# Images loaded on two queues, keys split out of PSUM, and half of the projections moved into the attention slots

## Chip, cores and metric

One Trainium2 chip, 8 cores, each with a slice of the queries and its own copy of the weights. The time is device microseconds of the slowest core. Nothing is exchanged between cores. TensorE is PE in the rows, VectorE DVE, ScalarE ACT, GpSimd POOL, SyncE SP.

## What is computed

The batch has four images with a text each. An image gives 196 patches, a text 512 tokens; with one class token each sequence has 709 places of 128 features. Cut to what matters here:

```
h = concat([class, patches @ W.T + b], 1) + pos;  h = concat([h, text], 1)   # (4, 709, 128)
n1 = layernorm(h)
q, k, v = split(n1 @ w_qkv + b_qkv), 8 heads of 16
att = softmax(q @ k.T / 4 + bias[head, i, j]) @ v
x = layernorm(n1 + att @ w_out + b_out);  x = layernorm(x + gelu(x @ w_mlp1) @ w_mlp2)
h = h + x
y = h + sum over the top 2 of 8 experts of weight * LSTM over the four images
```

## The kernel before

**Two phases.** front_phase (L377 to L920) makes tokens, norms, projections and attention and half of the closing layers; expert_phase (L923 on) runs the eight LSTM experts and the rest. A core handles NQ = 90 query places but needs keys and values of all 709. Each engine has its own program, written in the order in which it runs, and waits on semaphores; every order below is the order of the code.

**Loads.** All images go through SP's queue (L470 to L481): the token weights (296 KB), for each image b the patches in two transfers (574 and 90 KB) and the text (384 KB), then the bias (1994 KB), the closing weights (head_sum, w_out, b_v, w_mlp1, w_mlp2, router_w, pick, iota, 841 KB) and Wo, b, bo (540 KB). The keys' stacks (16 transfers of 178 KB, four an image) are issued behind them, and Wi and Wh (2048 KB each) last. ScalarE's queue (L502 to L509) has pos and add (192 KB each), ident (64), cols (4.5), rows (388), head_of (2), w_qkv (192) and w_q (128).

**Front of an image b.** TensorE's embed(b) (L790, 30 products at L797) makes tokens in PSUM; VectorE's sum_tokens(b) adds pos and takes the norm's statistics, with text_stats(b) for the text tiles; POOL's norm_terms(b) makes rstd and shift; apply(b) normalises four tiles on ScalarE (L541) and three on VectorE (L707). TensorE turns seven tiles (turn_normed, L809), ScalarE copies them to xT (L516), and project_qkv(b) (L812) makes keys (L817, L818), queries (L820) and values (L826). ScalarE adds the bias of keys and queries (L524, L526) and copies values (L531). VectorE's split_keys(b) casts keys and queries to a rounded upper part (L717, L718) and subtracts for the lower part (L720, L721). SP moves both parts side by side into the tile kS (L487), and POOL's spread_queries(b) (L620) lays the queries out by head. TensorE's order is: embed 0, 1, 2, turn 0, embed 3, project 0, turn 1, turn 2, project 1, turn 3, project 2, scores of slot 0, project 3.

**Attention slots.** There are N = 24 slots, six for each image; three (a group gi) share a half of the heads. In slot n TensorE runs scores(n+1) (four products, L849), then turn(n-2) (six transposes in two halves, L861, the first copied by ScalarE at L564, the second by VectorE at L760), and every third slot values (48 small products, L875) and later sums (L884). VectorE's bias_logits(n) (L730) reads the scores of a slot and ScalarE's exp follows (L581). Scores have two buffers in banks 0 to 3: scores(n) waits for biased(n-2). Turned tiles use banks 4 and 5, values and sums bank 6, and closing work of images 0 and 1 bank 7 from slot 17 on.

The two loops that the change reaches into:

```
for n in range(N + TURN_LAG + 2):          # TensorE, TURN_LAG = 2
    if n + 1 < N: scores(n + 1)
    ...
    if TURN_LAG <= n < N + TURN_LAG: turn(n - TURN_LAG)
    ...
for n in range(N + TURN_LAG + 3):          # VectorE
    if late: copy_turned(n - TURN_LAG - 1)
    if 1 <= n < N: bias_logits(n)
    if TURN_LAG + 1 <= n <= N + TURN_LAG and not late: copy_turned(n - TURN_LAG - 1)
```

## Time and profile before

| | us |
|---|---|
| median of 3 runs | 200.21 (200.19 to 202.12) |
| profiled execution, its own time | 200.87 |
| its span on core 1, the slowest | 199.1 |
| spans of the eight cores | 194.2 to 199.1 |
| TensorE busy | 166.0 (83%) |
| VectorE, ScalarE, POOL busy | 129.3, 114.8, 77.9 |

All rows are of core 1 in that one execution. Times count from the start of its span. A row of the timeline has start, duration of the group, engine, line, operation, output and inputs, count, and in brackets the idle time before it and what ended it.

### The profile page before, as it was taken

The page shows a single profiled execution, that of the slowest core. Times are in us where ns is not written, and L with a number is a line of the kernel's source. Part 1 is how long each engine was busy: PE and PEld are TensorE (multiplying, and loading weights), DVE is VectorE, ACT ScalarE, POOL GpSimd, SP SyncE. Part 2 cuts the span into 40 slices and gives each one's busy share as a digit, 9 for nine tenths or more (in the row PEclk, how much of TensorE's full clock was granted, in tenths as well). Part 3 has the DMA queues.
Part 4 walks back from the last instruction along what each step waited for, and adds up shares of the span by engine and source line. Part 5 has one row for each costly group of instructions (what it writes and reads, how often), then busy time and mean ns, then how long its engine had stood idle before and what let it go on. Part 6 is the DMA issues. An engine that isn't in the chain of part 4 may idle for free. (4 is left out here: it accounts for less than half of the span.)

```text
span 199.1 us, 4399 instructions; the slowest of 8 cores (194.2 to 199.1 us)
## 1 busy us (share of the span) xinstructions
PE 166.0 (83%) x1503; PEld 148.6 (75%) x1503; DVE 129.3 (65%) x445; ACT 114.8 (58%) x308; POOL 77.9 (39%) x164
## 2 busy tenths in 40 slices
PE   0097879771969999999985999789799999999993
PEld 0096879561758888878864899679599889999991
DVE  5011995951498888887658722876938799965433
ACT  0200076951277776758860598837457787756561
POOL 0100478961550431114113242573733554435231
PEclk9999999999799999999999558999969999999999
DMA  6999999995569940000000000000000000000000
GB/s 162 211 198 317 315 220 195 213 197 124 151 174 372 309 140 5 3 0 3 0 0 3 0 3 0 3 0 3 0 0 0 3 2 13 0 3 9 0 3 20
DMA packets 6453, 16.81 MB, mean 84 GB/s; under 512 B 1655, under 2 KB 3335, under 8 KB 6055
## 3 DMA queue, kind: packets, MB, share of 16 engines
q1 hardware_dynamic: 5279, 15.34, 29.5%
q10 hardware_dynamic: 1152, 1.19, 2.7%
q8 instruction: 12, 0.20, 0.4%
q14 instruction: 10, 0.08, 0.1%
HBM read 13.44 MB, written 0.18 MB: 68 GB/s over the span
## 5 line engine op out<-in xcount | busy, mean ns | idle before, releaser
L1047 ACT ACTIVATE e_gate<-ps,k_b 128x181 f32<-128x181 f32 (+3 forms) x120 | 38.9, 377 | 18.2 <-PE ps L1246 17.0
L1246 PE MATMUL ps<-k_n2T,k_Wi 128*128 128x90 f32 (+1 forms) x240 | 45.2, 288 | 0.0
L1246 PEld LDWEIGHTS ps<-k_n2T,k_Wi 128*128 128x128 f32 x240 | 41.7, 212 | 0.2
L1245 PE MATMUL ps<-e_start,k_Wh 128*128 128x181 f32 (+1 forms) x128 | 34.3, 351 | 2.6 <-DVE e_start L1151 2.6
L797 PE MATMUL ps<-f_w_tok,f_shared 128*128 128x128 f32 (+5 forms) x120 | 16.4, 301 | 12.4 <-DMA f_shared<-in_patches 12.4
L797 PEld LDWEIGHTS ps<-f_w_tok,f_shared 128*128 128x128 f32 (+5 forms) x120 | 15.6, 185 | 12.8 <-issue 10.3
L1106 POOL TENSOR_TENSOR e_ig<-e_gate 128x181 f32<-128x181 f32 (+2 forms) x24 | 11.5, 478 | 34.3 <-ACT e_gate L1047 34.3
L1245 PEld LDWEIGHTS ps<-e_start,k_Wh 128*128 128x128 f32 x128 | 20.1, 198 | 5.1 <-DVE e_start L1151 3.3
L849 PE MATMUL ps<-f_kS,f_q_hi 128*120 128x512 f32 (+1 forms) x48 | 17.9, 374 | 6.2 <-DMA f_kS<-f_k_lo 4.6
L581 ACT ACTIVATE f_logits<-f_logits,f_top 120x709 f32<-120x709 f32 x18 | 15.9, 887 | 8.7 <-DVE f_top L730 8.7
L541 ACT ACTIVATE k_Wi<-k_Wh,f_shift,f_rstd 128x128 f32<-128x128 f32 x16 | 6.6, 486 | 20.9 <-POOL f_shift L634 20.9
L730 DVE CUSTOM_DVE_ANT_0 f_logits<-ps,f_bias 120x709 f32<-120x709 f32 x18 | 15.8, 892 | 3.6 <-issue 3.6
L861 PE MATMUL ps<-k_ident,f_logits 120*128 120x120 f32 x108 | 14.4, 268 | 1.4 <-ACT f_shared L564 1.0
L760 DVE COPY f_shared<-ps 128x360 f32<-128x360 f32 x24 | 12.7, 529 | 4.1 <-PE ps L861 4.0
L849 PEld LDWEIGHTS ps<-f_kS,f_q_hi 128*120 128x120 f32 x48 | 9.0, 187 | 8.5 <-issue 4.8
L849 PE MATMUL ps<-f_kS,f_q_lo 128*120 128x512 f32 (+1 forms) x48 | 14.7, 339 | 0.0
L462 POOL TENSOR_TENSOR f_oT<-f_oT,f_inv 128x90 f32<-128x90 f32 x7 | 2.5, 363 | 27.4 <-DVE f_inv L766 27.4
L1263 PE MATMUL ps<-k_Wo,e_hs 128*90 128x128 f32 x64 | 12.1, 280 | 1.1 <-POOL e_hs L1115 1.0
L861 PEld LDWEIGHTS ps<-k_ident,f_logits 120*128 120x128 f32 x108 | 11.2, 141 | 2.2 <-ACT f_logits L581 0.9
L699 DVE BATCH_NORM_STATS2 f_stats<-k_Wh 128x6 f32<-128x128 f32 x16 | 3.5, 279 | 14.2 <-DMA k_Wh<-in_text 14.1
L1245 PE MATMUL ps<-e_state,k_Wh 128*128 128x90 f32 x64 | 12.1, 271 | 0.0
L564 ACT ACTIVATE f_shared<-ps 128x360 f32<-128x360 f32 x24 | 11.1, 464 | 1.2 <-PE ps L861 0.9
(157 smaller groups left out, 363.8 us busy)
## 6 DMA issues: line engine op xcount, KB each, us to landing
f_shared<-in_patches SPq DMA_DIRECT2D x4, 574.0 KB, 13.7
k_Wi<-in_Wi SPq DMA_DIRECT2D x1, 2048.0 KB, 8.9
k_Wh<-in_Wh SPq DMA_DIRECT2D x1, 2048.0 KB, 15.2
f_bias<-in_bias SPq DMA_DIRECT2D x1, 1994.1 KB, 27.5
k_Wh<-in_text SPq DMA_DIRECT2D x4, 384.0 KB, 16.1
f_kS<-f_shared SPq DMA_DIRECT2D x8, 177.5 KB, 4.2
f_kS<-f_k_lo SPq DMA_DIRECT2D x8, 177.5 KB, 4.4
k_w_mlp<-in_w_mlp SPq DMA_DIRECT2D x2, 256.0 KB, 20.0
```

The source lines that it names most:

```text
L564: act.activation(probs_at(n, 0), turned_at(0), ACT.Copy).then_inc(S["turned_act"], 1)
L581: act.activation(logits_at(n)[:, 0:T], logits_at(n)[:, 0:T], ACT.Exp, bias=s["top"][:, n:n + 1], scale=-1.0).then_inc(S["exp_done"], 1)
L730: dve.tensor_tensor_reduce(logits_at(n)[:, 0:T], scores_at(n)[:, 0:T], s["bias"][:, n % RT, :], -1.0, HIGHEST, ALU.add, ALU.min, s["top"][ ...
L760: dve.tensor_copy(probs_at(n, 1), turned_at(1)).then_inc(S["turned_dve"], 1)
L797: ins = pe.matmul(tokens_bank(b)[0:m, t * HID:(t + 1) * HID], patches[0:rows, b, k, first:first + m], w_tok[0:rows, k, :], start=k == 0, s ...
L849: ins = pe.matmul(scores_at(n)[:, x:y], q, s["kS"][:, g, b, x:y], start=part == "q_hi", stop=part == "q_lo")
L861: ins = pe.transpose(turned_at(half)[:, t, :], logits_at(n)[:, k0:k0 + P], keep["ident"][0:ROWS, 0:ROWS])
L1047: act.activation(gate(u, g), gate_psum(u, g), ACT.Tanh if g == GG else ACT.Sigmoid, bias=keep["b"][:, UNITS[u][1], g:g + 1]).then_inc(S["g ...
L1106: pool.tensor_tensor(s["ig"][:, rank(u) % 2, 0:WIDTH[st]], gate(u, IG), gate(u, GG), ALU.mult).then_inc(S["ig_ready"], 1)
L1245: pe.matmul(out, keep["Wh"][:, e, cols], begin(u, H), start=True, stop=False)
L1246: ins = pe.matmul(out[:, 0:x.shape[1]], keep["Wi"][:, e, cols], x, start=st == 0, stop=True)
L1263: ins = pe.matmul(y, s["hs"][:, e, st, :], keep["Wo"][:, e, :], start=False, stop=e == E - 1)
```

## The change

**Loads.** ScalarE's queue has pos and add, then images 1 and 3 (text ahead of patches). SP's queue has the token weights, image 0, ident, w_qkv, w_q, cols, head_of, image 2 (text ahead of patches) and rows. Behind the stacks of keys 0 comes the bias in six transfers, one a slot, each with its semaphore; behind the stacks of keys 1 the closing weights; behind those of keys 2 Wo, b and bo; then keys 3. kS, v, q_hi and q_lo shrink from four images to a ring of three, and k_hi gets a tile of its own.

**Keys.** ScalarE writes the upper parts k_hi and qT_hi straight from PSUM, with the bias; VectorE makes the lower parts from PSUM in one instruction each (PSUM + bias - upper part). The casts are gone.

**Projections.** Images 0 and 1 are projected ahead of the attention (keep_dense, low_dense, project_dense). TensorE's order is embed 0, 1, 2, turn 0, project 0, turn 1, embed 3, project 1, scores 0. Images 2 and 3 are cut into six pieces each, one a slot in slots 0 to 11: two of transposes (4 and 3 tiles), keys 0 to 511, keys 512 to 709 with the queries, values of 4 tiles and of 2. TensorE runs piece n between scores(n+1) and turn(n-2); ScalarE reads it behind exp(n); VectorE makes the lower parts behind its copy in slot n. Pieces 1 and 3 use bank 6, the others bank 7. Wi and Wh are issued when all pieces are made.

**Others.** POOL spreads queries 2 ahead of and queries 3 behind the normalising of groups 0 and 1 and prepares the closing work earlier. The waits for all closing weights ahead of the attention are gone from ScalarE, VectorE and TensorE; sums(0) has one.

```diff
         @block.sync
...
+            load_image(sp, 0)
+            sp.dma_start(keep["ident"][:], d["ident"]).then_inc(S["ident_in"], 16)
+            sp.dma_start(s["w_qkv"][:], d["w_qkv"]).then_inc(S["qkv_in"], 16)
+            sp.dma_start(s["w_q"][:], d["w_q"]).then_inc(S["qkv_in"], 16)
+            sp.dma_start(keep["cols"][:], d["cols"]).then_inc(S["cols_in"], 16)
+            sp.dma_start(s["head_of"][:], d["head_of"]).then_inc(S["heads_in"], 16)
+            load_image(sp, 2)
+            sp.dma_start(keep["rows"][:], every_partition(d["rows"], ROWS_N)).then_inc(S["rows_in"], 16)
...
+            stack_keys(0)
+            for i in range(RT):
+                sp.dma_start(s["bias"][:, i, :], d["bias"][:, i, :]).then_inc(bias_in[i], 16)
+            stack_keys(1)
...
         @block.scalar
...
+            load_image(act, 1)
+            load_image(act, 3)
...
+            def read_piece(f):
+                b, kind = piece(f)
+                bank = piece_bank(f)
+                act.wait_ge(S["piece_psum"], f + 1)
+                if kind == TURN_A:
+                    act.activation(xT[:, b % 2, 0:BANK], bank, ACT.Copy).then_inc(S["piece_copied"], 1)
...
+                elif kind == KEYS_A:
+                    keep_keys(b, bank, 0, BANK).then_inc(S["piece_copied"], 1)
+                elif kind == KEYS_B:
+                    keep_keys(b, bank[:, 0:TE - BANK], BANK, TE).then_inc(S["k_hi_ready"], 1)
+                    keep_queries(b, bank, 2 * P).then_inc(S["piece_copied"], 1)
...
             apply(0)
-            act.wait_ge(S["vectors_in"], 64)
+            copy_tokens(0)
             apply(1)
-            copy_tokens(0)
+            act.wait_ge(S["cols_in"], 16)
+            keep_dense(0)
+            copy_tokens(1)
+            copy_values(0)
             apply(2)
...
+            keep_dense(1)
+            copy_values(1)
             apply(3)
...
+                if n < PIECES_N:
+                    read_piece(n)
                 if n >= G_TILES + TURN_LAG + 1 and (n - TURN_LAG - 1) % G_TILES == 0:
                     copy_out((n - TURN_LAG - 1) // G_TILES - 1)
...
         @block.vector
...
+            def low_keys(b, bank, x, y):
+
+                if b >= 2 and x == 0:
+                    dve.wait_ge(stacked[b % 2], STACKS)
+                return dve.scalar_tensor_tensor(s["k_lo"][:, b % 2, x:y], bank, keep["cols"][:, C_BK:C_BK + 1],
+                                                s["k_hi"][:, b % 2, x:y].bitcast(F32), ALU.add, ALU.subtract)
...
             apply(1)
+            dve.wait_ge(S["cols_in"], 16)
+            low_dense(0)
+            apply(2)
             text_stats(3)
             sum_tokens(3)
+            low_dense(1)
             dve.memset(logits_at(LOGIT_BUFS - 1)[:, T:TPAD], 0.0).then_inc(S["padded"], 1)
...
             apply(3)
...
-                if 1 <= n < N:
+                if n < N:
                     bias_logits(n)
                 if TURN_LAG + 1 <= n <= N + TURN_LAG and not late:
                     copy_turned(n - TURN_LAG - 1)
+                if n < PIECES_N:
+                    low_piece(n)
...
         @block.tensor
...
+            for b in range(3):
+                embed(b)
+            turn_dense(0)
+            project_dense(0)
+            turn_dense(1)
+            embed(3)
+            project_dense(1)
+            scores(0)
             for n in range(N + TURN_LAG + 2):
                 if n + 1 < N:
                     scores(n + 1)
+                if n < PIECES_N:
+                    project_piece(n)
```

## Rows read from the trace of the kernel before

**Rows 1.** Waits of TensorE over the span: total us, times, longest.

```profile
PE ps L797 <- DMA f_shared<-in_patches: 12.4, 3, 10.3
PE ps L849 <- DMA f_kS<-f_k_lo: 4.6, 1, 4.6
```

**Rows 2.** Windows: length, busy us (count) of each engine, granted clock, DMA.

```profile
50.00:51.00 1.00, 1.00 (x4) 0.75 (x4) 1.00 (x4) 0.00 (x0) 0.00 (x0) 0.50 0.16 39
...
52.00:53.00 1.00, 1.00 (x7) 0.77 (x5) 0.00 (x0) 0.00 (x0) 1.00 (x2) 0.77 0.59 133
...
60.00:65.00 5.00, 5.00 (x80) 4.42 (x78) 3.73 (x11) 3.77 (x7) 0.00 (x0) 1.00 1.00 367
```

**Rows 3.** Timeline of TensorE in the attention slots.

```profile
58.28 0.78 PE L861 MATMUL ps<-k_ident,f_logits 120*128 120x120 f32 x6
...
58.83 0.47 PE L849 MATMUL ps<-f_kS,f_q_hi 128*120 128x512 f32 x1
...
59.72 0.81 PE L861 MATMUL ps<-k_ident,f_logits 120*128 120x120 f32 x6
...
68.44 1.14 PE L875 MATMUL ps<-f_shared,f_v 128*32 128x90 f32 x48
...
73.84 1.14 PE L875 MATMUL ps<-f_shared,f_v 128*32 128x90 f32 x48
```

**Rows 4.** Groups of the page: count, busy us, mean ns, idle before.

```profile
L581 ACT ACTIVATE f_logits<-f_logits,f_top 120x709 f32<-120x709 f32 x18 | 15.9, 887 | 8.7 <-DVE f_top L730 8.7
...
L730 DVE CUSTOM_DVE_ANT_0 f_logits<-ps,f_bias 120x709 f32<-120x709 f32 x18 | 15.8, 892 | 3.6 <-issue 3.6
```

**Rows 5.** Timeline of TensorE: projections of an image.

```profile
30.57 1.02 PE L817 MATMUL ps<-k_Wi,f_w_qkv 128*128 128x512 f32 x2
...
31.77 0.57 PE L820 MATMUL ps<-k_Wi,f_w_q 128*128 128x90 f32 x4
...
32.18 1.53 PE L826 MATMUL ps<-f_w_qkv,k_Wi 128*128 128x128 f32 x12
...
37.07 0.50 PE L818 MATMUL ps<-k_Wi,f_w_qkv 128*128 128x198 f32 x2
```

**Rows 6.** Timeline of ScalarE and VectorE: reads of the projections, and apply.

```profile
29.05 0.89 ACT L516 ACTIVATE k_Wi<-ps 128x896 f32<-128x896 f32 x1
...
31.72 1.65 ACT L541 ACTIVATE k_Wi<-k_Wh,f_shift,f_rstd 128x128 f32<-128x128 f32 x4 [1.78 <-POOL f_shift L634]
...
50.12 0.89 DVE L721 TENSOR_TENSOR f_k_lo<-f_shared 128x710 fp32r<-128x710 f32 x1
...
53.30 0.56 ACT L524 ACTIVATE f_shared<-ps,k_cols 128x90 f32<-128x90 f32 x2 [7.95 <-PE ps L820]
...
53.75 0.85 ACT L526 ACTIVATE f_shared<-ps,k_cols 128x710 f32<-128x710 f32 x1
```

**Rows 7.** DMA: rate in 40 slices of the span, and landings, min/median/max or median.

```profile
GB/s 162 211 198 317 315 220 195 213 197 124 151 174 372 309 140 5 3 0 3 0 0 3 0 3 0 3 0 3 0 0 0 3 2 13 0 3 9 0 3 20
...
k_Wh<-in_Wh SPq DMA_DIRECT2D x1, 2048.0 KB, 15.2
...
DMA to landing us min/median/max: 2.7/4.2/11.9
```

**Rows 8.** Timeline of TensorE: embed 0 and 2, transposes of image 0.

```profile
10.32 5.75 PE L797 MATMUL ps<-f_w_tok,f_shared 128*128 128x128 f32 x30 [10.32 <-DMA f_shared<-in_patches]
...
21.68 3.57 PE L797 MATMUL ps<-f_w_tok,f_shared 128*128 128x128 f32 x30 [0.69 <-DMA f_shared<-in_patches]
...
26.47 0.96 PE L809 MATMUL ps<-k_ident,k_Wi 128*128 128x128 f32 x7 [1.22 <-ACT k_Wi L541]
```

**Rows 9.** Timeline of VectorE and POOL around a spread of queries.

```profile
29.79 1.49 POOL L121 TENSOR_TENSOR f_rstd<-f_veps,f_minus_half 128x7 f32<-128x7 f32 x1
...
36.39 4.09 DVE L707 TENSOR_SCALAR k_Wi<-k_Wh,f_mom,f_rstd 128x128 f32<-128x128 f32 x3
...
37.15 1.39 POOL L620 TENSOR_TENSOR f_q_hi<-f_qT_hi,f_head_of 128x720 fp32r<-128x720 f32 x1
```

More of the change, by code:

```diff
@@ L57 @@
 STEPS = B
+RING = 3
 EPS = 1e-5
@@ L402, in front_phase @@
         text_in = tuple(S[f"text_in{b}"] for b in range(B))
+        bias_in = tuple(S[f"bias_in{i}"] for i in range(RT))
         stacked = (S["stacked0"], S["stacked1"])
@@ new lines, in stack_keys @@
+            def stack_keys(b):
+                if b >= RING:
+                    sp.wait_ge(S["s_psum"], RT * (b - RING + 1))
+                for part, (src, ready) in enumerate(((s["k_hi"], S["k_hi_ready"]), (s["k_lo"], S["k_lo_ready"]))):
+                    sp.wait_ge(ready, b + 1)
+                    for g in range(GROUPS):
+                        sp.dma_start(s["kS"][part * GD:(part + 1) * GD, g, b % RING, :].bitcast(F32),
+                                     src[g * GD:(g + 1) * GD, b % 2, :].bitcast(F32)).then_inc(stacked[b % 2], 16)
@@ L543, in apply, with keep_queries, keep_keys @@
                 ins.then_inc(S["normed_act"], 1)
+            def keep_queries(b, bank, first):
+                if b >= 2:
+                    act.wait_ge(S["q_spread"], b - 1)
+                for g in range(GROUPS):
+                    ins = act.activation(s["qT_hi"][:, b % 2, g, :], bank[:, first + g * P:first + g * P + NQ], ACT.Identity,
+                                         bias=keep["cols"][:, C_BQ + g:C_BQ + g + 1])
+                return ins
+            def keep_keys(b, bank, x, y):
+                if b >= 2 and x == 0:
+                    act.wait_ge(stacked[b % 2], STACKS)
+                return act.activation(s["k_hi"][:, b % 2, x:y], bank, ACT.Identity, bias=keep["cols"][:, C_BK:C_BK + 1])
@@ L570, in copy_out @@
                 act.activation(s["oT"][:, gi % 2, :], values_psum, ACT.Copy).then_inc(S["oT_ready"], 1)
-            act.wait_ge(loads["closing"], 16 * 8)
             for n in range(N + TURN_LAG + 2):
@@ L664, in _ @@
                     pool.wait_ge(S["bo_step"], 2 * part + 2)
-            prepare_closing(pool, keep, c, C)
-            for gi in range(1, 4):
+            for gi in range(2, 4):
                 normalise(pool, gi)
@@ L785, in _ @@
                     third_residual(dve, keep, c, C, 0)
+            dve.wait_ge(loads["closing"], 16 * 8)
             normalise(dve, B * GROUPS - 1)
@@ L799, in embed, with turn_normed, keys, queries @@
                 ins.then_inc(S["tokens_psum"], 1)
-            def turn_normed(b):
+            def turn_normed(b, bank, x, y):
+                for t in range(x, y):
+                    ins = pe.transpose(bank[:, (t - x) * P:(t - x + 1) * P], n1[:, b % 2, t, :], keep["ident"][:])
+                return ins
+            def keys(b, bank, x, y):
+                return pe.matmul(bank[:, 0:y - x], s["w_qkv"][:, HID:2 * HID], xT[:, b % 2, x:y], start=True, stop=True)
+            def queries(b, bank, first):
+                for g in range(GROUPS):
+                    ins = pe.matmul(bank[:, first + g * P:first + g * P + NQ], s["w_q"][:, g, :], xT[:, b % 2, TPAD:TPAD + NQ],
+                                    start=True, stop=True)
+                return ins
@@ L1335, in build @@
         C = semaphores(nc, ctx, CLOSING_SEMS, "c_")
-        loads = semaphores(nc, ctx, "bias closing outputs experts", "l_")
+        loads = semaphores(nc, ctx, "closing outputs experts", "l_")
         ps = ctx.enter_context(nc.psum_tensor("ps", [P, 8 * BANK], F32))
```

291 lines of the change are left out of this document (164 added, 127 removed).

## The prediction

> **What bounds the kernel now.** I read the waits of TensorE first [rows 1]: 12.4 us for the images' patches, three times, and 4.6 us once in front of the first attention scores, for the stacked keys of image 0, whose four small transfers queue behind the loads. The windows [rows 2] show what that second wait does: TensorE has idled 4.6 us up to 49.1, and the granted clock is 0.50 (1.2 GHz) in 50 to 51 and 0.77, on its way back to 1.00, in 52 to 53. Later, in 60 to 65, TensorE is busy 5.00 of 5.00 at 1.00. Then the timeline of TensorE in the attention [rows 3]: the transposes of tile 0 start at 58.28, scores at 58.83, the next transposes at 59.72. So scores cost 0.89 and transposes 0.55, with nothing between them, and the value products come every 5.41 us (68.44, 73.84), three slots apart. 3 x 1.44 plus 1.1 for the values is 5.4: in the slots TensorE has no air. ScalarE's exp and VectorE's bias_logits take 0.89 each [rows 4]; with one copy each of half a microsecond both keep pace. So the front is bound by loads and handovers up to 58.28, and the slots by TensorE; I found nothing behind them that moves of itself, so a shift of the slots is a shift of the end.
>
> **What the change takes away.** Two of four dense projections leave the front, each of transposes 0.96 [rows 8], keys 1.02 + 0.50, queries 0.57, values 1.53: 4.6 us of TensorE [rows 5]. The wait for the stacked keys goes, as their transfers no longer stand behind bias and closing weights, and with it the half clock after it. VectorE's two casts per image go; ScalarE writes the upper part from PSUM and VectorE subtracts once (about as long as the 0.90 of the old subtraction [rows 6]). The bias comes in six pieces behind the first stacks, when the queue is empty; I count it at nothing, since the first needs 332 KB (under 2 us at the 200 GB/s of [rows 7]) and VectorE is some 8 us away from it. If that cover went, slot 0 would wait for it. The expert weights are issued after slot 11 instead of at 57.8. They landed 15.2 us after issue [rows 7], so at about 92, and the expert phase starts near 109: hidden by 17 us. Closing weights land near 55 and their first reader is in slot 6, near 65. POOL's reordered work costs nothing in the slots: two spreads of 2.8 us beside an engine that idles there.
>
> **What is late next: image 2.** TensorE's order is still embed 0, 1, 2 and only then the transposes of image 0. Before, patches of image 2 landed at 21.7, where embed 2 began on them [rows 8]. Bytes up to there: 3056 KB on SP's queue and 1163 KB on ScalarE's, 4.2 MB in about 19.4 us of transfer. After, patches 2 stand on SP's queue behind 1734 KB of weights and image 0 and text 2, with 2480 KB of images on the other queue beside them: 5262 KB. By landed bytes alone (217 KB per us) that is 26.5; by the moved bytes of the profile, which reach 5.39 MB near 23 [rows 7], it is 23. The queues seem to share by packet (tiny loads of cols and ident held ScalarE's queue as long as large ones), and two loads of tiny packets, some 2 us, now stand ahead of text 2. I take 25.0 and keep 22 to 27. Patches 0 stay near 10.5, patches 1 come near 15. Then embed 0 runs 10.5 to 16.3 (5.75 as before), embed 1 to 19.9 (3.57 [rows 8]), and TensorE idles 5.1 us. As in [rows 2] a gap of that size brings the half clock; about 3.4 us passed at it there, so 1.7 us is lost: embed 2 takes 5.3 and ends at 30.3. The gap of 0.69 us before embed 2 cost nothing [rows 8].
>
> The Trainium skill, "DMA: Bandwidth & Descriptors", section "Issuing engines are not separate DMA queues", says that loads started by two engines interleave on the same 16 DMA engines and save only issue time. By that rule, which the sum above has not used, patches 2 would be later in the same measure as bytes were put ahead of them. The trace is of two minds: with both queues at work it moved 198 to 211 GB/s and then 317, with one alone 195 to 220 [rows 7].
>
> **The chain from 30.3.** Transposes 0 to 31.25 (before they began at 26.47 [rows 8], so 3.8 us late). Copy 0.89, keys and queries 1.9: 34.05. ScalarE keeps keys 0.85 and queries 0.56 [rows 6]: 35.5. VectorE's lower parts, 0.4 + 0.9: 36.8. From there POOL spreads the queries 2 x 1.39: 39.6, and the stacks, whose last is issued at 37.4, land 2.7 later (the shortest landing of theirs, the last of [rows 7]): 40.1. TensorE meanwhile: values 0 to 35.45, transposes 1 to 36.45, embed 3 to 40.0, keys, queries and values of image 1 to 43.3. So neither spread nor stacks are waited for. VectorE has apply 2 at 36.8 beside POOL's spread: the same three instructions took 4.09 us beside the same spread before [rows 9], against 0.8 to 1.0 otherwise. So they end near 40.2. Text statistics and token sums of image 3 follow (0.87 + 0.75 + 1.3): 43.15. POOL's terms, of which 1.49 is the power [rows 9], to 45.3; ScalarE's apply 3, 1.65 [rows 6]: 46.95. VectorE: lower parts 1 to 44.65, apply 3 to 46.4, a cast, bias of slot 0 to 47.5. Behind it ScalarE: exp 0 0.89, copy of piece 0 0.6, exp 1 0.89, copy of piece 1 0.5: 50.4. Piece 2 (keys, 1.02) needs both copies: 51.5. The transposes of slot 0 end at 52.1, against 58.83: 6.7 us earlier.
>
> **The slots.** Nine pieces follow (3 to 11): 0.50 + 0.57 + 1.53 for image 2, 4.6 for image 3, 7.2 us, all on TensorE, which has no air [rows 3]. To this come new waits. A piece of keys stands behind its slot's scores; ScalarE reads it only after that slot's exp, and VectorE's lower part waits for ScalarE, with the next bias_logits, and behind it the copy of transposed tiles, queued behind the wait. In slot 3 ScalarE has exp until 54.6 and the reads of keys and queries until 55.6; VectorE's lower parts end at 56.3, bias_logits 4 at 57.1 and its copy at 57.7. TensorE, through with scores 5, piece 4 and the first half of the transposes at 56.8, needs that copy for the second half and waits 0.9 us. For image 3 there is a slack of a value product (1.1) and no such wait. ScalarE's copy_out, now behind a read of a piece, holds the sums by 0.3 and 0.65. Bounds: 0 where TensorE's longer slots hide all, 4 us where both key pieces cost 2 us each. I take 1.9. So from the end of the first transposes to the value product of group 2 it is 15.0 (73.84 - 58.83) + 7.2 + 1.9 = 24.1: that product starts at 76.2 against 73.84, 2.4 us later. From slot 12 on nothing is changed but the ring of three, whose waits are for tiles six slots back.
>
> The sum: -6.7 + 7.2 + 1.9 = +2.4 us. The profiled execution took 200.87 us (span 199.1 and 1.8 around it), so 203.3; it lies 0.66 above the median of the runs, 200.21, and on that scale the forecast is 202.6 us.
>
> The Trainium skill, "SBUF — State Buffer", section "Who interferes with whom", has the port pair of VectorE and GpSimd as an exclusive lock for instructions like apply's, and leaves VectorE's reads of PSUM out of it. By that rule the spreads of images 2 and 3 in the slots cost VectorE nothing, as assumed. The 4.09 us in [rows 9] agree with the first half.
>
> **Rivals.** (1) Patches 2 come in time. If they land at 22.0, the gap is 2.1 us, the clock stays up and embed 2 ends at 25.6, 4.7 us before the forecast's 30.3: 2.4 - 4.7 = -2.3, 197.9 us. For it: in [rows 7] moved bytes run ahead of landings, as the bias flowed beside the images, which it no longer can. Against it: the tiny loads ahead, and SP's share of the engines. It decides at about 23.5. (2) In between: patches 2 at 24 with a gap that costs little, or waits in the slots near 0: about -1.5 us on the forecast, 201.1, no change. (3) The slots stall twice: each piece of keys costs 2 us in VectorE's queue as bias_logits waits for ScalarE; 4.0 instead of 1.9 and a later patches 2 (26): 205.5. (4) The change doesn't relieve the front at all, as the chain through tokens of image 3 (sums, norm, apply) sets slot 0: it is in my chain already, and is worth the 0.8 us by which it stands behind TensorE.
>
> **Chances.** Forecast 0.44, rival 1 0.22, rival 2 0.22, rival 3 0.12. 1% is 2 us, about what a measurement of this kernel can tell from no change. The forecast's own range is 200.5 to 204.5, so a quarter of it counts as no change. Faster by over 1% 0.22, within 1% 0.34, slower by over 1% 0.44. Range 197.0 to 206.0: rival 1 and 3 inside, the ends of the DMA estimate with them.
>
> **What would show it.** Embed 2 starts near 25 after a gap of some 5 us, with a granted clock near 0.5 in the stretch behind it; the first transposes of slot 0 end near 52; values of group 0 to 2 come some 8 us apart instead of 5.4; TensorE waits for VectorE's copy in slot 2. I am wrong if embed 2 starts before 23.5, if TensorE was not the bound of the slots (value products under 7 us apart), or if the slots behind 12 shift otherwise than the first twelve.

## The result, and the profile after

The changed kernel takes 205.62 us, the median of 10 runs (203.21 to 220.74), beside 201.02 us for the kernel before on the same chip. The ratio is 1.018, with a 95% interval of 1.012 to 1.024: slower by 1.8%, or 3.6 us. Slow runs, in most of which one die was granted a lower clock, as in the one at 220.74, are left out of the ratios here; the two medians alone would give 1.023. The profiled execution took 203.83 us (span 201.7 on core 6), against 200.87 before: +2.96 us. The forecast had +2.4, and 202.6 on the scale of the medians with 200.5 to 204.5 as its own range: the profiled execution fits that, the median of 205.62 lies above it and inside the outer range of 197.0 to 206.0.

The waits of TensorE, the view of [rows 1], on core 6 of the changed kernel:

```profile
PE ps L897 <- DMA f_shared<-in_patches: 13.2, 2, 11.9
PE ps L986 <- DVE f_top L829: 5.7, 1, 5.7
...
PE ps L1025 <- ACT f_oT L640: 1.5, 3, 0.8
PE ps L998 <- DVE f_shared L857: 1.3, 2, 1.0
```

The 4.6 us for the stacks of keys are gone. In their place stands one wait of 5.7 us for VectorE's bias_logits in front of the scores of slot 2 (L986), and the small waits in the slots: 1.5 and 1.3 us.

The timeline of TensorE around the embeds, against [rows 8]:

```profile
11.94 9.83 PE L897 MATMUL ps<-f_w_tok,f_shared 128*128 128x128 f32 x60 [11.94 <-DMA f_shared<-in_patches]
23.07 3.57 PE L897 MATMUL ps<-f_w_tok,f_shared 128*128 128x128 f32 x30 [1.30 <-DMA f_shared<-in_patches]
26.48 0.93 PE L903 MATMUL ps<-k_ident,k_Wi 128*128 128x128 f32 x7
```

Embed 2 starts at 23.07 after a gap of 1.30 us and takes 3.57 us, its length at the full clock. The transposes of image 0 begin at 26.48; before, they began at 26.47 on core 1. These are single cores: over all eight they begin at 26.4 to 29.1 (mean 27.4), against 23.1 to 26.7 before (mean 25.3), so 2.1 us later. The rates in 40 slices, for [rows 7]:

```profile
GB/s 133 271 307 304 133 5 109 260 251 245 3 230 26 3 144 304 354 182 3 0 3 0 0 5 0 2 0 3 0 0 0 5 2 11 3 0 9 0 3 20
```

Now the stretch in which TensorE waits, all engines. It answers to [rows 9]:

```profile
41.05 4.09 DVE L784 TENSOR_SCALAR k_Wi<-k_Wh,f_mom,f_rstd 128x128 f32<-128x128 f32 x3 [0.80 <-POOL f_rstd L122]
...
42.08 1.38 POOL L695 TENSOR_TENSOR f_q_hi<-f_qT_hi,f_head_of 128x720 fp32r<-128x720 f32 x1
...
45.21 0.89 DVE L829 CUSTOM_DVE_ANT_0 f_logits<-ps,f_bias 120x709 f32<-120x709 f32 x1
...
46.16 0.78 PE L986 MATMUL ps<-f_kS,f_q_hi 128*120 128x512 f32 x1 [5.66 <-DVE f_top L829]
```

VectorE's apply of image 3, three instructions of one tile each, starts at 41.05 and takes 4.09 us. POOL's two spreads of image 1 run from 42.08 to 44.81. The same 4.09 stands in [rows 9]: that too is the apply of image 3, the last of the four, there beside the spread of image 0. The bias of slot 0 can start only at 45.21, and TensorE, which has idled 5.66 us, goes on at 46.16 with 0.78 us for a product that takes 0.47 in [rows 3]. The windows, as in [rows 2], say why: the granted clock is 0.50 for the 5 us behind the wait (46 to 51), though TensorE is busy.

```profile
46.00:47.00 1.00, 0.84 (x2) 0.73 (x3) 0.93 (x5) 0.80 (x2) 0.78 (x6) 0.50 1.05 234
47.00:50.00 3.00, 3.00 (x11) 2.45 (x11) 0.96 (x3) 2.67 (x5) 0.00 (x0) 0.50 1.05 282
50.00:51.00 1.00, 1.00 (x2) 0.23 (x1) 0.00 (x0) 0.00 (x0) 0.00 (x0) 0.50 0.20 23
```

And the slots, against [rows 3]:

```profile
49.39 1.96 PE L907 MATMUL ps<-k_Wi,f_w_qkv 128*128 128x512 f32 x2
51.14 1.32 PE L998 MATMUL ps<-k_ident,f_logits 120*128 120x120 f32 x6
...
57.58 0.53 PE L998 MATMUL ps<-k_ident,f_logits 120*128 120x120 f32 x3 [0.99 <-DVE f_shared L857]
...
59.80 1.14 PE L1014 MATMUL ps<-f_shared,f_v 128*32 128x90 f32 x48
...
67.31 1.14 PE L1014 MATMUL ps<-f_shared,f_v 128*32 128x90 f32 x48
...
71.61 0.46 PE L1025 MATMUL ps<-f_oT,f_head_sum 128*128 128x90 f32 x2 [0.85 <-ACT f_oT L640]
...
75.95 1.14 PE L1014 MATMUL ps<-f_shared,f_v 128*32 128x90 f32 x48
```

Transposes of slot 0 (x6) start at 51.14 and, by the next scores at 52.21, end there. The piece of keys ahead of them took 1.96 us at half clock, against 1.02 in [rows 5]. Values of group 0, 1 and 2 start at 59.80, 67.31 and 75.95: 7.51 and 8.64 us apart, where three slots took 5.41 before. TensorE is busy 7.21 of the 7.51 us and 7.79 of the 8.64. From there on the distances are those of before (the closing product of group 1 comes 35.2 us behind values 2, before 35.1).

The first value product and the first closing product of group 1 (L174 before, L175 after) on each core, from the timelines (us from the start of the span):

```
core                     0      1      2      3      4      5      6      7    mean
values 0, before      63.47  63.02  59.60  62.12  58.58  62.16  61.08  61.84   61.48
values 0, after       59.32  61.32  61.22  60.71  59.12  59.76  59.80  61.77   60.38
closing 1, before    110.34 108.98 105.57 108.10 104.52 108.16 107.02 107.81  107.56
closing 1, after     110.63 112.66 112.53 112.03 110.45 111.11 111.14 113.09  111.70
```

The slots begin 1.1 us earlier on the mean core, and what follows them begins 4.1 us later. On the latest core it is 2.75 us later. The way from the one to the other is 5.2 us longer on the mean core.

### The profile page after: what moved, and what is told of

It reads as the page before. It is cut to its first block and busy times, and to the rows that moved or that the text cites. A ratio compares the mean times of both kernels' runs of the same rounds, so it can differ in the third digit from the quotient of the medians.

```text
span 201.7 us, 4431 instructions; the slowest of 8 cores (198.6 to 201.7 us)
## 1 busy us (share of the span) xinstructions
PE 166.1 (82%) x1503; PEld 148.2 (73%) x1503; DVE 129.1 (64%) x443; ACT 115.9 (57%) x314; POOL 76.3 (38%) x164
## 5 line engine op out<-in xcount | busy, mean ns | idle before, releaser
L1389 PE MATMUL ps<-k_n2T,k_Wi 128*128 128x90 f32 (+1 forms) x240 | 43.3, 277 | 0.0
L1389 PEld LDWEIGHTS ps<-k_n2T,k_Wi 128*128 128x128 f32 x240 | 39.7, 201 | 0.2
L897 PE MATMUL ps<-f_w_tok,f_shared 128*128 128x128 f32 (+5 forms) x120 | 16.9, 310 | 13.2 <-DMA f_shared<-in_patches 13.2
L897 PEld LDWEIGHTS ps<-f_w_tok,f_shared 128*128 128x128 f32 (+5 forms) x120 | 16.4, 192 | 13.4 <-issue 11.9
L1388 PEld LDWEIGHTS ps<-e_start,k_Wh 128*128 128x128 f32 x128 | 19.8, 195 | 5.1 <-DVE e_start L1294 3.4
L986 PE MATMUL ps<-f_kS,f_q_hi 128*120 128x512 f32 (+1 forms) x48 | 18.3, 383 | 5.7 <-DVE f_top L829 5.7
L998 PE MATMUL ps<-k_ident,f_logits 120*128 120x120 f32 x108 | 15.3, 275 | 2.4 <-DVE f_shared L857 1.3
L998 PEld LDWEIGHTS ps<-k_ident,f_logits 120*128 120x128 f32 x108 | 12.2, 146 | 5.2 <-issue 2.2
L857 DVE COPY f_shared<-ps 128x360 f32<-128x360 f32 x24 | 12.7, 530 | 4.5 <-PE ps L998 4.1
L986 PEld LDWEIGHTS ps<-f_kS,f_q_hi 128*120 128x120 f32 x48 | 9.3, 194 | 7.9 <-DVE f_top L829 5.9
L986 PE MATMUL ps<-f_kS,f_q_lo 128*120 128x512 f32 (+1 forms) x48 | 15.0, 347 | 0.0
L1310 DVE TENSOR_TENSOR e_state<-e_gate,e_tc 128x181 f32<-128x181 f32 (+1 forms) x16 | 7.5, 467 | 6.0 <-ACT e_tc L1197 5.4
```

What stands on the lines that cost most here:

```text
L857: dve.tensor_copy(probs_at(n, 1), turned_at(1)).then_inc(S["turned_dve"], 1)
L897: ins = pe.matmul(tokens_bank(b)[0:m, t * HID:(t + 1) * HID], patches[0:rows, b, k, first:first + m], w_tok[0:rows, k, :], start=k == 0, s ...
L986: ins = pe.matmul(scores_at(n)[:, x:y], q, s["kS"][:, g, b % RING, x:y], start=part == "q_hi", stop=part == "q_lo")
L998: ins = pe.transpose(turned_at(half)[:, t, :], logits_at(n)[:, k0:k0 + P], keep["ident"][0:ROWS, 0:ROWS])
L1388: pe.matmul(out, keep["Wh"][:, e, cols], begin(u, H), start=True, stop=False)
L1389: ins = pe.matmul(out[:, 0:x.shape[1]], keep["Wi"][:, e, cols], x, start=st == 0, stop=True)
```

## The experiments

Two theories stood after this. Theory A: three separate costs, the spread that holds apply 3 (with the half clock behind it), the pieces on a TensorE without air, and the small waits. Against it: that loads or the chain through image 2's patches set the start of the slots anyway, and that the slots stretch for another reason than TensorE's own work.

**The spread behind the statistics of image 3.** POOL's order is changed, nothing else.

```diff
-            spread_queries(1)
             keep_own(3)
+            spread_queries(1)
```

> The changed kernel with one edit: POOL does keep_own(3), which waits for VectorE's apply 3, ahead of spreading the queries of image 1. Theory A (the spread holds VectorE's three tensor_scalar of apply 3, 41.05 to 45.1 in the changed kernel, and with them bias of slot 0, and TensorE's 5.7 us gap brings the half clock): apply 3 takes 0.8 to 1.0, the gap shrinks to 2 to 3 us, the granted clock stays at 1.00, the first transposes of slot 0 end near 47.5 to 48.5 instead of 52.3; 3.5 to 5 us less than the changed kernel, ratio to before 0.992 to 1.0. Theory B (apply 3 is long for another reason, or the queries of image 1 then come late for slot 6): ratio 1.015 or more.

Measured: 200.25 us, ratio to the kernel before 0.998 (0.994 to 1.003), so 2.0% below the changed kernel's ratio. The stretch in its timeline, core 6:

```profile
40.89 1.16 DVE L784 TENSOR_SCALAR k_Wi<-k_Wh,f_mom,f_rstd 128x128 f32<-128x128 f32 x3 [0.79 <-POOL f_rstd L122]
...
42.10 0.89 DVE L829 CUSTOM_DVE_ANT_0 f_logits<-ps,f_bias 120x709 f32<-120x709 f32 x1
...
42.94 1.39 POOL L695 TENSOR_TENSOR f_q_hi<-f_qT_hi,f_head_of 128x720 fp32r<-128x720 f32 x1
...
43.05 0.49 PE L986 MATMUL ps<-f_kS,f_q_hi 128*120 128x512 f32 x1 [2.70 <-DVE f_top L829]
```

Apply 3 takes 1.16 us instead of 4.09 with the same instructions on the same data; the spread now begins at 42.94, beside bias_logits, which keeps its 0.89. TensorE's wait falls from 5.66 to 2.70, and the first value product is at 56.23 instead of 59.80 on core 6, 55.4 to 57.0 over the cores. That is 3.6 us for 2.9 taken off the instruction, as the scores at 43.05 start at full speed (0.49). Theory A had the clock stay at 1.00, and there it missed: behind the gap of 2.70 it falls a microsecond later, to 0.60 in 44 to 45 and 0.50 in 45 to 47, so most of the half clock remains (0.69 in 47 to 48, then 1.00). The spread was the cause of the 4.09.

**The last lower part a slot later.** VectorE makes the lower part of piece n in slot n+1, behind the copy of turned tiles.

```diff
-                if n < PIECES_N:
-                    low_piece(n)
+                if 1 <= n <= PIECES_N:
+                    low_piece(n - 1)
```

> The changed kernel with one edit: VectorE makes the lower parts of a key piece one slot later, behind the next bias_logits and copy, so it doesn't wait for ScalarE in the same slot. Theory A (these waits cost some 1 to 2 us between the value products of groups 0 and 2): from the start of values 0 to values 2 it is 15 or less instead of 16.15, the wait of TensorE for the copy in slot 2 (0.99 us) is gone; 1 to 2 us less than the changed kernel, ratio 1.008 to 1.013. Theory B (TensorE's own work fills the slots, and what is not waited for there is waited for at the next key piece, whose bank is freed later): within 0.5 us of the changed kernel, ratio 1.016 to 1.02.

Measured: 202.58 us, ratio 1.001 (0.993 to 1.009). Waits of TensorE on core 0:

```profile
PE ps L1025 <- ACT f_oT L640: 1.1, 3, 0.5
PE ps L998 <- ACT f_shared L634: 1.0, 2, 0.7
```

The wait for VectorE's copy, L998 on DVE, is no more in the list, and the sums wait 1.1 instead of 1.5. Values 0 and 2 are 15.75 us apart instead of 16.15, so theory A's 15 or less did not come. Most of the gain lies ahead of values 0, as the wait of 0.99 us does. Core 6, from the scores behind the wait for bias_logits to values 0:

```profile
48.36 0.78 PE L986 MATMUL ps<-f_kS,f_q_hi 128*120 128x512 f32 x1 [5.64 <-DVE f_top L829]
...
60.44 1.14 PE L1014 MATMUL ps<-f_shared,f_v 128*32 128x90 f32 x48
```

That is 12.08 us, against 13.64 (46.16 to 59.80) in the changed kernel. With the 0.4 behind it the edit takes 2.0 us out of the slots, 1.0% of the kernel. The 1.7% between the two ratios is not shown: the ratio rests on three runs of 199.12 to 201.74 us, and the median of all ten is 1.008 of the 200.99 us of the kernel before beside it.

**Image 0 turned and projected ahead of embed 2.**

```diff
-            for b in range(3):
+            for b in range(2):
                 embed(b)
...
+            embed(2)
```

> The changed kernel with one edit: TensorE turns and projects image 0 ahead of embed 2. Theory A (slot 0 is set by the chain of image 3 and by apply 3, not by image 0): transposes 0 near 24.8 instead of 26.5, but embed 2, transposes 1 and embed 3 end no earlier than now, and the first transposes of the slots stay within 1 us of 52.3; ratio 1.013 to 1.02. Theory B (as the forecast had it, everything hangs on the transposes of image 0 behind embed 2): the slots start 1.7 us earlier, ratio 1.009 or less.

Measured: 222.75 us, ratio 1.112, far from both theories. This experiment tested neither. VectorE's own order still has the sum of tokens 2 ahead of apply 1, so turning image 1 waits for embed 2. Its timeline:

```profile
34.60 0.29 DVE L764 TENSOR_TENSOR k_Wh<-ps,k_Wh 128x128 f32<-128x128 f32 x1 [10.44 <-PE ps L897]
...
37.41 1.75 PE L903 MATMUL ps<-k_ident,k_Wi 128*128 128x128 f32 x7 [2.92 <-DVE k_Wi L784]
```

VectorE idled 10.44 us for embed 2, and image 1's transposes come at 37.41 (31.50 in the changed kernel). Values 0 start 6.5 us behind those of the changed kernel on the mean core, 8.4 on this core 6. On top of that one die was granted less:

```profile
die 0 (median of its cores): 206.5 us, clock 0.934
die 1 (median of its cores): 219.4 us, clock 0.818
```

From 60 us on cores 4 to 7 show a clock between 0.73 and 0.83 in this execution. On the other die the late slots are all there is to see: its median core takes 206.5 us, 6.3 more than that die in the changed kernel. All five runs were of this kind: in each, four to eight cores had a mean clock of 0.81 to 0.83 and took 216.6 to 221.4 us, the others 0.93 to 0.94 and 205.2 to 211.7. So the late slots are worth some 6 us, and the rest of the ratio of 1.112 is the lower clock. Why every run of this program had it was not settled.

**One queue for the images, as before.** SP loads all four images in turn, and the vectors and weights go back to ScalarE's queue. Each text comes behind its patches again, as in the kernel before, so patches 2 have one text less ahead of them: the run tests queue and order together.

```diff
-            load_image(sp, 0)
...
-            load_image(sp, 2)
...
+            for b in range(B):
+                load_image(sp, b)
...
-            load_image(act, 1)
-            load_image(act, 3)
```

> The changed kernel with the image loads as in the kernel before: all images on SP's queue (text behind patches), the vectors and projection weights on ScalarE's. Theory A (the queues share the same engines, so the second queue only changes the order): patches 0 land at 10.3 instead of 11.9, patches 2 near 21.5 instead of 23.1, patches 3 near 26 and text 3 near 28, which embed 3 at 32 hides; the slots start within 1 us of the changed kernel, up to 1 us sooner; ratio 1.012 to 1.02. Theory B (two queues of large loads move more): with one queue patches 2 and text 3 come later than 24 and 31 and the kernel loses 1 us or more, ratio above 1.022.

Measured: 203.43 us, ratio 1.014 (1.005 to 1.023), not to be told from the changed kernel's 1.018. First value products start at 55.8 to 60.4, mean 57.9, against 60.4 after: 2.5 us sooner on the mean core, 1.35 on the latest; theory A had allowed 1 us. Rates in slices, and the embeds of core 5:

```profile
GB/s 170 203 210 335 228 8 136 152 247 202 131 233 26 3 144 244 308 290 3 0 3 0 0 5 0 2 0 3 0 0 0 5 2 11 3 0 9 0 3 20
```

```profile
17.48 8.77 PE L893 MATMUL ps<-f_w_tok,f_shared 128*128 128x128 f32 x60 [1.84 <-DMA f_shared<-in_patches]
26.09 0.93 PE L899 MATMUL ps<-k_ident,k_Wi 128*128 128x128 f32 x7
```

Summed over the first five slices of 5 us, one queue gives 1146 GB/s and two queues 133+271+307+304+133 = 1148. That says little of the queues, as it is all that there was to move: the loads up to the images' end are 5650 KB, and both runs were through with them by 25 us. The first 20 us, with much left to move, compare the rates: from windows of 5 us on every core, two queues moved 253 GB/s on the mean core (247 to 259), one queue 245 (216 to 274). So the mean rate differs by 3%, and the spread over the cores by much more. With one queue image 0 is there at 9.7 to 11.6 us, image 1 is waited for on four cores until 17.5 to 19.6, and embed 2 ends at 23.1 to 28.1. With two, image 0 is there at 11.4 to 12.8, image 1 is waited for on no core, and all eight wait for image 2 until 22.5 to 23.5. How much of this is the second queue and how much the text ahead of the patches, this run can't tell. Together they gained nothing here.

**Image 3's pieces left out.**

```diff
+                if b == B - 1:
...
+                    pe.matmul(bank[:, 0:4], s["w_qkv"][:, HID:2 * HID], xT[:, b % 2, 0:4], start=True, stop=True
+                              ).then_inc(S["piece_psum"], 1)
+                    return
```

> The changed kernel with the work of image 3's six pieces left out: each is one product of 4 columns, one read and one lower part of 4 columns, with the same semaphores; the last six slots use the keys, queries and values of image 1 or 0 that lie there. Theory A (TensorE has no air in the slots, so the pieces cost their own 4.6 us, and the waits around them 1 to 2 us more): values 0 to 1 and 1 to 2 come 5.4 to 5.8 us apart instead of 7.5 and 8.6, and the kernel is 5 to 6 us below the changed one, ratio 0.985 to 0.993. Theory B (the slots are bound by the waits between ScalarE and VectorE, which stay): 3 us or less, ratio above 1.003.

The transposes, keys, queries and values of image 3 give way to one product of 4 columns a piece, and the reads of ScalarE and VectorE shrink with them. Measured: 200.98 us, ratio 0.995 (0.989 to 1.000), 2.3% below the changed kernel's; the profiled execution took 200.16, 3.7 us below. Value products of core 6:

```profile
62.17 1.14 PE L1037 MATMUL ps<-f_shared,f_v 128*32 128x90 f32 x48
...
68.13 1.14 PE L1037 MATMUL ps<-f_shared,f_v 128*32 128x90 f32 x48
...
74.88 1.14 PE L1037 MATMUL ps<-f_shared,f_v 128*32 128x90 f32 x48
```

They are 5.96 and 6.75 us apart, 12.7 together instead of 16.15. The dense projections of an image are 4.6 us of TensorE [rows 5], and the six small products that stand in for the pieces leave about 1.0. So 3.6 us of work less gave 3.4 us between the value products, and the kernel's gain lies between the 3 us of theory B and the 5 to 6 of theory A. As the reads shrank too, the run alone doesn't say which engine gave them; that TensorE did follows with its idle time, 0.30 and 0.85 us in these two stretches of the changed kernel. It has next to no air in the slots.

**The first two edits together.**

> The changed kernel with the edits of e1 (POOL's spread of image 1 behind apply 3) and e2 (lower parts one slot later) together. Theory A (the lock and the waits in the slots are apart): the gains add, ratio 0.98 to 0.99. Theory B (both remove the same wait): ratio as e1, 0.996 or more.

Measured: 198.64 us, ratio 0.980 (0.972 to 0.988); value products start at 53.2 to 57.4. The gains add, as far as the ratios can tell: 1.018 - 0.020 - 0.017 would be 0.981, and with 0.010 for the second edit 0.988, at the end of the interval. The profiles say it more closely. From the transposes of image 0 to values 2 the mean core takes 49.1 us in the changed kernel, 45.4 with the spread late, 47.3 with the lower part late, and 43.3 with both: 3.7 and 1.8 alone, 5.8 together. With these two edits of order the change is faster than the kernel before.

**All three: spread late, lower part late, one queue.**

> The changed kernel with three edits together: POOL splits image 3's token statistics ahead of image 1's spread (as in the run with the spread late), VectorE's last low piece a slot later, and all image loads on SyncE's queue as in the kernel before. Theory A (the costs are separate: 4.09 us of apply beside the spread, 1 us of waits, and a second queue that gains nothing): the one queue is worth up to the 0.4% it showed alone, so the time is 197 to 199 us, ratio to the kernel before 0.975 to 0.985, values 0 at 53 to 57 us. Rival (with apply no longer held, the chain through the patches is what ends last, so that the queue decides): below 196.5, ratio under 0.975, or, if the second queue then does help, above 200, ratio over 0.99.

Measured: 197.60 us, ratio 0.977 (0.968 to 0.986), inside what theory A gave, and not to be told from the two edits alone. Value products start at 48.5 to 55.7, mean 51.7 (54.7 with the two edits), earlier than theory A's 53 to 57. The slots gained 3 us on the mean core and the kernel hardly 1, because the cores now lie apart. Core 6 and core 0:

```profile
9.90 11.76 PE L893 MATMUL ps<-f_w_tok,f_shared 128*128 128x128 f32 x90 [9.90 <-DMA f_shared<-in_patches]
21.50 0.93 PE L899 MATMUL ps<-k_ident,k_Wi 128*128 128x128 f32 x7
```

```profile
18.06 8.84 PE L893 MATMUL ps<-f_w_tok,f_shared 128*128 128x128 f32 x60 [2.25 <-DMA f_shared<-in_patches]
26.74 0.93 PE L899 MATMUL ps<-k_ident,k_Wi 128*128 128x128 f32 x7
```

On core 6 three embeds run in one group of 11.76 us, from 9.90 on, since each image was there in time, and image 0's transposes start at 21.50. On core 0 the patches of image 1 came a little late: a gap of 2.25 us, then two embeds in 8.84 us instead of 7.1, transposes at 26.74. The spans of these two cores are 186.7 and 196.5 us, and the time is that of the latest.

**The stacks ahead of the bias, in the kernel before.** Of the change this has only the order of the loads behind the images: closing weights behind the stacks of image 2, Wo, b and bo last, with the waits for the closing weights moved to their first readers. The bias stays in one transfer ahead of the stacks.

```diff
-            sp.dma_start(s["head_sum"][:], d["head_sum"]).then_inc(loads["closing"], 16)
...
             for b in range(B):
...
+                if b == 3:
+                    sp.dma_start(s["head_sum"][:], d["head_sum"]).then_inc(loads["closing"], 16)
...
+            for name in ("Wo", "b", "bo"):
+                sp.dma_start(keep[name][:], d[name]).then_inc(loads["outputs"], 16)
```

> The kernel before with its projections, casts and image loads untouched; only the order of SP's later transfers changes: the closing weights go behind the stacked keys of image 2 and Wo, b, bo behind all of them, and the waits for closing weights move to their first readers, as in the change. Theory A (what the change gains is the wait of 4.6 us for the stacked keys and the half clock after it, and it needs no moved projections for that): scores 0 start near 44.5 instead of 49.1, the clock stays at 1.00, first transposes of slot 0 end near 52.5 instead of 58.8, ratio 0.965 to 0.98. Theory B (the bias alone, 2 MB and still ahead, keeps the stacks late): stacks land after 45, ratio 0.985 to 1.0.

Measured: 198.59 us, ratio 0.980 (0.970 to 0.990). Waits of TensorE on core 6:

```profile
PE ps L850 <- DVE f_top L730: 3.1, 1, 3.1
```

The 4.6 us for f_kS are gone, and 3.1 for f_top have come. The order of the loads alone, with every projection where it was, makes the kernel 2.0% faster (1.0 to 3.0%).

**The same, with POOL's spread later.**

```diff
-            spread_queries(0)
             keep_own(3)
+            spread_queries(0)
```

> The kernel of e5 with one more edit: POOL does keep_own(3) ahead of spreading the queries of image 0. Theory A (the port is held by the spread: VectorE's apply 3 takes 4.09 us in the kernel before as well, and images 1 to 3 are split behind it): apply 3 takes 1 to 1.2 us, everything on TensorE behind the transposes of image 3 comes some 3 us sooner; ratio 0.95 to 0.97. Theory B (scores 0 now wait for spread 0, which starts 3 us later): no gain over e5.

Measured: 198.44 us, ratio 0.986 (0.976 to 0.996): no gain over the run before, against the 0.95 to 0.97 of theory A. Apply 3 took 1.15 us instead of 4.09, but other instructions of VectorE now stand beside the spreads (core 5):

```profile
40.51 0.52 DVE L718 CAST f_shared<-f_shared 128x710 fp32r<-128x710 f32 x1
...
42.95 0.85 DVE L717 CAST f_qT_hi<-f_shared 128x180 fp32r<-128x180 f32 x1 [0.73 <-ACT f_shared L527]
...
43.65 1.40 POOL L620 TENSOR_TENSOR f_q_lo<-f_qT_lo,f_head_of 128x720 fp32r<-128x720 f32 x1
43.72 1.71 DVE L718 CAST f_shared<-f_shared 128x710 fp32r<-128x710 f32 x1
...
52.04 0.50 PE L850 MATMUL ps<-f_kS,f_q_hi 128*120 128x512 f32 x1 [3.62 <-DVE f_top L730]
```

The cast of the keys (L718) takes 0.52 us at 40.51, with no spread beside it, and 1.71 at 43.72: it ends at 45.43, 0.38 us behind the spread that began at 43.65. The smaller cast ahead of it takes 0.85 instead of 0.25. So the hold moved from apply to the casts, and TensorE waits 3.62 us for bias_logits in the end, at 52.04.

**The same, keys and queries split straight from PSUM.** This is the change's second part, put into the kernel of the run before.

```diff
-                dve.tensor_copy(s["qT_hi"][:, b % 2], q_full(b))
-                dve.tensor_copy(k_hi[:, b % 2, :], k_full(b)).then_inc(S["k_hi_ready"], 1)
...
+                dve.scalar_tensor_tensor(s["k_lo"][:, b % 2, :], kq_banks[:, 0:TE], keep["cols"][:, C_BK:C_BK + 1],
+                                         k_hi[:, b % 2, :].bitcast(F32), ALU.add, ALU.subtract).then_inc(S["k_lo_ready"], 1)
...
-                    pe.wait_ge(S["kq_kept"], b)
+                    pe.wait_ge(S["k_lo_ready"], b)
```

> The kernel before with its loads reordered and POOL's spread later (the run with stacks and spread), and of the change only one part: keys and queries are split straight from PSUM, ScalarE writing the high part and VectorE the lower part from the bank, with all four images projected ahead of the slots as before. Theory A (POOL's spread holds VectorE's instructions that read and write SBUF alone; those that read PSUM are not held): VectorE's casts of 0.25 and 0.53 us, which took up to 0.99 and 1.71 beside the spread, are gone, no lower part takes over 1.1 us, TensorE's wait of 3.6 us for the bias sums shrinks to 1 to 2 us, ratio to the kernel before 0.96 to 0.975. Rival (the bank of keys and queries is held until VectorE has read it, and TensorE waits for that instead): a new wait of TensorE of 1 us or more on the projection's banks, ratio 0.98 or more.

Measured: 197.18 us, ratio 0.983 (0.975 to 0.990). VectorE and POOL around a spread, and TensorE's waits, core 0:

```profile
37.30 0.95 DVE L724 SCALAR_TENSOR_TENSOR f_k_lo<-ps,k_cols,f_shared 128x710 fp32r<-128x710 f32 x1
...
41.42 1.39 POOL L622 TENSOR_TENSOR f_q_lo<-f_qT_lo,f_head_of 128x720 fp32r<-128x720 f32 x1
...
41.88 0.53 DVE L721 SCALAR_TENSOR_TENSOR f_qT_lo<-ps,k_cols,f_qT_hi 128x90 f32<-128x90 f32 x2 [2.71 <-ACT f_qT_hi L528]
42.33 0.95 DVE L724 SCALAR_TENSOR_TENSOR f_k_lo<-ps,k_cols,f_shared 128x710 fp32r<-128x710 f32 x1
```

```profile
PE ps L821 <- ACT k_Wi L517: 1.7, 2, 1.0
...
PE ps L853 <- DVE f_top L733: 1.1, 1, 1.1
...
PE ps L821 <- DVE f_k_lo L724: 0.9, 1, 0.9
```

The lower parts take 0.95 at 37.30, with no spread beside them, and the same 0.53 and 0.95 at 41.88 and 42.33, beside the spread that ran from 41.42 to 42.81. So these instructions, with one input in PSUM and one in SBUF, are not held. The wait for f_top fell from 3.6 to 1.1. But the ratio missed the 0.96 to 0.975 of theory A: TensorE now waits 0.9 us for the bank of keys (L821 for f_k_lo) and 1.7 for ScalarE's copies, 0.2 to 0.7 in the run before. So the rival's ratio, 0.98 or more, came, with its wait a little under the 1 us that it asked for. In the time the split straight from PSUM is worth nothing that these runs can tell. In the profiles the way from the transposes of image 0 to values 0 fell from 33.0 to 30.8 us on the mean core.

## Why the prediction came out as it did

The sign was as forecast. The time was near it, +2.96 us in the profiles and +3.6 by the ratio against +2.4, but that is luck in part: the slots' start was met only because three steps ahead of it were wrong by amounts that cancel. By its own test, "I am wrong if embed 2 starts before 23.5", it was wrong on the loads: embed 2 starts at 22.5 to 23.5 on all cores, while the value products, 7.5 and 8.6 us apart, and the slots behind the twelfth passed the other two tests.

| step | forecast | core 6 |
|---|---|---|
| gap ahead of embed 2 | 5.1 | 1.30 |
| embed 2 starts | 25.0 | 23.07 |
| embed 2 takes | 5.3 | 3.57 |
| transposes 0 start | 30.3 | 26.48 |
| apply 3 on VectorE takes | about 1.1 | 4.09 |
| bias of slot 0 ends | 47.5 | 46.1 |
| from there to the end of the first transposes | 4.6 | 6.1 |
| first transposes end | 52.1 | 52.2 |
| wait for VectorE's copy in the slots | 0.9 | 0.99 |
| waits of the sums | 0.3, 0.65 | 0.30, 0.85 |
| values 2 start | 76.2 | 75.95 |

**Patches of image 2: wrong by 3.8 us.** The step took 25.0 between 22 and 27. The lower estimate, by moved bytes, gave 23, and that is what came. I had added 2 us for transfers of tiny packets; on core 6 cols and head_of land at 19.6 and 19.8, just behind w_q at 19.5, so they cost about 0.3. Embeds 0 and 1 also ended later than forecast (21.8 against 19.9), so the gap was short. On the mean core the transposes of image 0 begin at 27.4, so there the step is wrong by 2.9 us. On core 6 the gap cost no clock. On cores 1, 2, 3 and 7 gaps of 1.8 to 2.9 us did cost it, as on core 7:

```profile
22.91 6.33 PE L897 MATMUL ps<-f_w_tok,f_shared 128*128 128x128 f32 x30 [2.94 <-DMA f_shared<-in_patches]
```

```profile
24.00:27.00 3.00, 3.00 (x16) 3.00 (x16) 0.00 (x0) 0.00 (x0) 1.64 (x5) 0.50 0.00 0
```

6.33 us instead of 3.57, at a granted clock of 0.50. The forecast's half clock was the right mechanism on these cores; its size of 1.7 us would have been 1.5 to 2.8. The cores with it start their value products 0.9 to 2.6 us behind those without. The length of the gap doesn't decide it alone: core 4 idled 2.40 us and kept 1.00, core 2 idled 1.83 and lost it.

The Trainium skill, "DMA: Bandwidth & Descriptors", section "Issuing engines are not separate DMA queues", says that loads of two issuers interleave on the same engines and that only the cost of issuing is saved. The mean rates of the first 20 us agree within 3%, 245 GB/s with one queue for the images and 253 with two; single cores lie between 216 and 274.

**Apply 3 beside the spread: wrong by 2.9 us.** The forecast charged 4.09 us to apply 2, beside POOL's spread of image 0, from [rows 9], and took apply 3 as free. It had misread the row: the apply of 4.09 us in the kernel before is that of image 3, which follows the lower parts of image 0. In the changed kernel POOL's order puts the spread of image 1 right behind the terms of image 3, so apply 3 meets a spread again, and apply 2 meets one too. Measured: apply 2 took 3.04 us and apply 3 4.09. The experiment with the spread late shows the price: 1.16 instead of 4.09, and 2.0% of the kernel.

The Trainium skill, "SBUF — State Buffer", section "Who interferes with whom", describes the port pair that VectorE and GpSimd share as a lock that one of them holds for a whole instruction; casts and apply's kind can want it, and an instruction with no more than one input in SBUF, outside the two-port modes, does not. This case agrees on both: 4.09 against 1.16 for apply, 1.71 against 0.52 for a cast within SBUF, and 0.95 either way for the subtraction that reads PSUM. I had cited the rule, and applied it to the slots and to apply 2 alone.

**Half clock behind the new wait: 1.5 us not counted.** Scores, keys and transposes between 46.16 and 52.2 ran at a granted clock of 0.50. The forecast let TensorE idle in that place and forgot what it had itself read in [rows 2] of such gaps. Together, on core 6: -3.8, then +2.4 at the end of bias 0, then +1.5: +0.1 at 52.2.

**The slots: right.** Nine pieces of 7.2 us and 1.9 us of waits gave 24.1 from the first transposes to values 2; measured 23.75 (75.95 - 52.2). The run without image 3's pieces shows that a microsecond of pieces is about a microsecond of the slots. The run with the lower part late shows that the waits were real and of the size: from 54.29, where its first transposes end by the next scores, to values 2 at 76.18 it takes 21.9 us, 1.85 less. The forecast's two key places, 0.9 in slot 2 or 3 and 0.85 for the sums, were met.

**Size.** +2.4 was forecast on core 1's rows, whose slots started later than the mean core's before (63.02 against 61.48). The profiled pair gives +2.96, the closing product of the mean core +4.1, the ratio +3.6. The change makes the cores more alike (spans 194.2 to 199.1 before, 198.6 to 201.7 after), so what it costs on the slowest is less than on the others. The median of the runs, 205.62, is next to rival 3's 205.5, but not by rival 3's mechanism.

**The rivals.** Rival 1 (patches in time) had its condition, embed 2 before 23.5, and embed 2 ended at 26.6 on four cores, a microsecond behind the stated 25.6; its 197.9 us didn't come, as the chain was then bound by apply 3 behind POOL. The run with the spread late takes that bound off and stands at 199.72 in its profile, 1.15 below the kernel before, half of rival 1's gain. Rival 4, the chain through image 3's tokens, is what set slot 0; I gave it 0.8 us and it had 5.7, of which 2.7 stayed with the spread late. Rival 3's stall of 2 us for each piece of keys did not occur.

**Why slower at all.** The change took the wait of 4.6 us and two projections, 9.2 us, out of the front. Of these 2.0 us came back as pieces ahead of the end of the first transposes, and 7.2 us went, with 2 us of waits, into slots without air. On the mean core the transposes of image 0 begin 2.1 us later. The front then fell short by 3 us of a held VectorE, which the kernel before had too (moving it there gained nothing), and 1.5 us of half clock behind the new wait. With two edits of order it is at 0.980, and the plain reordering of the loads in the kernel before is at 0.980 too: the pieces themselves gain nothing measurable over that. The nearest pair says the same: the run with all three edits has the pieces (197.60 us, 0.977), the one with keys and queries from PSUM has all four images projected ahead (197.18 us, 0.983), and both have one queue and the late spread; their intervals overlap.

## What to carry to other kernels

Work moved out of a front that waits pays only if the place it moves to has idle time on the same engine; here value products 5.41 us apart with no gap between told that it had none, and the wait could be removed more cheaply by issuing the needed transfer ahead of the unneeded ones. When a step moves forward, list again which long POOL instructions over SBUF now stand beside which VectorE instructions over SBUF, and put the spread behind the one that is waited for. A forecast whose total fits is to be opened at each step: here three errors of 1.5 to 4 us cancelled. And a row that is to price a step is to be traced to its image and its neighbours first: here it was the apply of image 3, and was charged to image 2.

## What the hardware showed that was not expected

- In the rows read, VectorE's instructions over SBUF (apply, casts) that meet one of POOL's 1.39 us spreads end 0.1 to 0.6 us behind it: 4.09 against 1.16, 1.71 against 0.52, 0.85 against 0.25 us.
- The clock fell after gaps much shorter than the 4.6 us of [rows 2]: in the changed kernel it fell to 0.50 behind gaps of 1.83 and 2.94 us on cores 2 and 7, so that such a gap cost up to 2.8 us more than itself. The length of the gap doesn't tell it alone: it stayed at 1.00 on core 4 (idle 2.40 us ahead of embed 2), and in the run with the lower part late on core 5 (idle 3.60).
- With the images on two queues, texts ahead of patches, image 2 landed at about the same moment on all cores (embed 2 at 22.5 to 23.5). With one queue, patches first, embed 2 ended up to 5 us apart between cores, and some cores never waited behind image 0. The mean rate of the first 20 us was 253 and 245 GB/s.
- A program with its slots 6.5 us late on the mean core took 222.75 us, 11% above the kernel before. In each of its five runs four to eight cores had a mean granted clock of 0.81 to 0.83; cores at 0.93 or more took 205.2 to 211.7 us, the others 216.6 to 221.4. Why the clock fell in every run is open.
